# Layer-norm statistics and group sums of the first block moved between engines in a two-block kernel

### Which function is being tuned?

```python
x = L0_attn_X                                    # (16, 512, 128), float32
x = x + 0.5 * _L0_ffn_ref(_layernorm(x), kernel, bias, a, b)   # int4-rounded kernel, plus a @ b, plus bias
x = x + _L0_attn_ref(_layernorm(x), W_Q, W_K, W_V, W_G, W_O, gn_weight, gn_bias)
x = x + 0.5 * _L0_ffn_ref(_layernorm(x), kernel, bias, a, b)
x = x + 0.5 * _L1_ffn_ref(_layernorm(x), w_router, W1, b1, W2, b2)      # best half of the tokens only
x = x + _L1_attn_ref(_layernorm(x), Wq, Wk, Wv, Wg, Wo, gnorm_w)
x = x + 0.5 * _L1_ffn_ref(_layernorm(x), w_router, W1, b1, W2, b2)
...
# _L0_attn_ref: 8 heads of 16; scores = (Q K^T) * decay, causal, no softmax; Y = scores V
mu = Y.mean(-1, keepdims=True)                   # over the 16 elements of a head
var = Y.var(-1, keepdims=True)
Yn = ((Y - mu) / jnp.sqrt(var + EPS)).reshape(b, s, h * dv) * gn_weight + gn_bias
gate = X @ W_G
gate = gate * jax.nn.sigmoid(gate)
return gate * Yn @ W_O
```

### What does the change do?

The stream x1 carries a column ahead for the squares and one behind for its mean, and is formed without its mean: the FFN's weights, the low-rank factor and the bias are centred ahead, and the input's mean is taken out of `xb` (on VectorE in lane 0, on ScalarE in lane 1). The variance of x1 comes from ScalarE's squares (`ss_ret`) in the place of VectorE's `var_ret`, and GpSimd's `x1c` is gone. In the first block the attention's output is transposed first; ScalarE squares it in the token layout (`ysq`), and VectorE sums the squares of each head in the place of TensorE's `sums`. The bias moves from the first load to the masks, which go from ScalarE's queue to SyncE's; the value weights are centred after lane 0's x1; `up0` is issued as two halves; the numbers of warm-up products and the order of the lanes are others.

```diff
-WARM = (7, 5, 1)
-WARM_STEPS = {("carry", A, 0): 1, ("gturn", A, 0): 3, ("hturn", A, 0): 6, ("gturn", B, 0): 5,
-              ("up0", B, 0): 1, ("hturn", B, 1): 1, ("up0", B, 1): 3}
+WARM = (8, 4, 2)
+WARM_STEPS = {("turn", A, 0): 8, ("gturn", A, 0): 3, ("wo", A, 0): 2, ("hturn", A, 0): 4,
+              ("qk", A, 1): 2, ("qk", B, 0): 2, ("gturn", B, 0): 6, ("hturn", B, 0): 1,
+              ("up0", B, 0): 1}
...
-    "vector": ("x1 var_ret q k gate mask0 mask1 heads roots t2 norm0 norm1 x2 x3 h srep rank weigh x4",
+    "vector": ("x1 q k gate mask0 mask1 heads roots t2 norm0 norm1 x2 x3 h srep rank weigh x4",
                "q k gate um mask0 mask1 heads t2 norm0 norm1 x2 h srep rank weigh x4"),
-    "scalar": ("xt_ret v tanh qt kt um centre1 y centre2 gt xt_f2 ss_mod xt_mod act0 act1 tanh_w act2 act3 base",
+    "scalar": ("spread xt_ret ss_ret v tanh qt kt um centre1 y ysq centre2 gt xt_f2 ss_mod xt_mod act0 act1 tanh_w act2 act3 base",
                "xt_ret ss_ret v qt kt tanh sq gt ss_mod xt_mod base act0 act1 tanh_w act2 act3"),
-    "gpsimd": ("xb root_f1 root_ret x1c um_sum gw gb late x2b root_f2 root_mod scales",
+    "gpsimd": ("xb root_f1 root_ret um_sum gw gb late x2b root_f2 root_mod scales",
...
-        lead = sb("lead", [P, 4, P])
-        kern_s, cen, ident, bias_b = (lead[:, n, :] for n in range(4))
-        masks = sb("masks", [P, P + 2 + H0])
-        tri, hm, heads_s = masks[:, 0:P], masks[:, P:P + 2], masks[:, P + 2:]
+        lead = sb("lead", [P, 3, P])
+        kern_s, cen, ident = (lead[:, n, :] for n in range(3))
+        masks = sb("masks", [P, 2 * P + 2 + H0])
+        bias_b, tri, hm, heads_s = masks[:, 0:P], masks[:, P:2 * P], masks[:, 2 * P:2 * P + 2], masks[:, 2 * P + 2:]
...
+                load(masks[:], masks_d, "mask_in")
...
-            nc.tensor.transpose(bank(1, 0, 0, P), peaks[:], ident).then_inc(s["peaks_t"], 1)
-            pe.wait_ge(s["lora_in"], 16)
-            nc.tensor.matmul(bank(1, 1, 0, P), fab_s[:, 0:P], fab_s[:, P:2 * P], start=True, stop=True).then_inc(s["lora"], 1)
-            warm_up(WARM[1])
+            nc.tensor.transpose(bank(1, 0, 0, P), amax[:, 0:1].to_broadcast((P, P)), ident).then_inc(s["peaks_t"], 1)
+            pe.wait_ge(s["lora"], 1)
+            nc.tensor.matmul(bank(1, 3, 0, P), fab_s[:, 0:P], fab_s[:, P:2 * P], start=True, stop=False)
+            warm_up(WARM[1], 0, 3)
             pe.wait_ge(s["w_raw"], 1)
-            nc.tensor.matmul(bank(1, 3, 0, P), cen, w_ffn[:], start=True, stop=True).then_inc(s["cen_ffn"], 1)
+            nc.tensor.matmul(bank(1, 3, 0, P), cen, w_ffn[:, 0:P], start=False, stop=True).then_inc(s["cen_ffn"], 1)
             warm_up(WARM[2])
...
-                    tilewise_halves(b, (2, 3), xtin[b][:].rearrange("p (j n) -> p j n", j=NT), w_ffn[:], P, "ffn")
-                    if b == 0:
-
-                        pe.wait_ge(s["qkvg_in"], 16)
-                        pe.wait_ge(s["w_value"], 1)
-                        nc.tensor.matmul(bank(1, 0), cen, w_qkvg[:].rearrange("p a n -> p (a n)"), start=True, stop=True) \
-                            .then_inc(s["cen_qkvg"], 1)
+                    tilewise_halves(b, (2, 3), xtin[b][:].rearrange("p (j n) -> p j n", j=NT), w_ffn[:], W, "ffn")
+                    pe.wait_ge(s["w_value" if b else "qkvg_in"], 1 if b else 16)
+                    nc.tensor.matmul(bank(1, b, 0, 2 * P), cen, w_qkvg[:, 2 * b:2 * b + 2, :].rearrange("p a n -> p (a n)"),
+                                     start=True, stop=True).then_inc(s["cen_qkvg"], 1)
...
-                elif step == "sums":
-
-                    wait(pe, "sq", b, 1)
-                    wait(pe, "yt", b, 1)
-                    pe.wait_ge(s["mask_in"], 16)
-                    for j in range(NT):
-                        mm = nc.tensor.matmul(bank(b, 0, j * H0, H0), sq[b][:, j * P:(j + 1) * P], heads_s, start=True,
-                                              stop=True, skip_group_check=True)
-                    mm.then_inc(s["sums", b], 1)
...
-                    wait(pe, "xt", b, 2 * TURNS["mod", blk])
-                    up(b, 0, 2)
+                    for half in range(2):
+                        wait(pe, "xt", b, 2 * TURNS["mod", blk] - 1 + half)
+                        mm = nc.tensor.matmul(bank(b, 2, half * 2 * P, 2 * P), w1_s[:, 0, :],
+                                              xt[b][:, 2 * half:2 * half + 2, :].rearrange("p j n -> p (j n)"), start=True, stop=True,
+                                              skip_group_check=True)
+                    mm.then_inc(s["up", b], 1)
...
+            def spread(b):
+                wait(act, "mean", b, 1)
+                wait(act, "xb", b, 1)
+                for j in range(NT):
+                    nc.scalar.activation(xb[b][:, j, 0:P], xb[b][:, j, 0:P], ACT.Identity, bias=mv[b][:, 0, j:j + 1]) \
+                        .then_inc(s["xc", b], 1)
+
+
+            def queries_keys():
+                act.wait_ge(s["cen_qkvg"], 1)
+                nc.scalar.copy(w_qkvg[:, 0:2, :].rearrange("p a n -> p (a n)"), bank(1, 0, 0, 2 * P)).then_inc(s["w_qkvg"], 1)
+
+            def values_gates():
+                act.wait_ge(s["cen_qkvg"], 2)
+                nc.scalar.copy(w_qkvg[:, 2, :], bank(1, 1, 0, P))
+                nc.scalar.activation(w_qkvg[:, 3, :], bank(1, 1, P, P), ACT.Copy, scale=GATE_SIZE).then_inc(s["w_qkvg"], 1)
...
-                    nc.scalar.activation(chunks(sq[b][:, 0:S]), y, ACT.Square).then_inc(s["sq", b], 1)
                     nc.scalar.copy(chunks(yt[b][:]), y).then_inc(s["yt", b], 1)
+                elif step == "ysq":
+                    for half in range(2):
+                        wait(act, "ytok", b, half + 1)
+                        nc.scalar.activation(sq[b][:, 2 * half * P:2 * (half + 1) * P], bank(b, 2 + half, 0, 2 * P), ACT.Square) \
+                            .then_inc(s["sq", b], 1)
...
-                    for j in range(NT):
-                        square(b, x4, j, ve_ret, "ve_ret", "x", NT + j + 1)
+                    act.wait_ge(s["const"], 4)
+                    for j in range(NT):
+                        square(b, (x1, x4)[blk], j, ve_ret, "ve_ret", "x", NT * blk + j + 1)
...
-                elif step == "x1c":
-                    wait(pool, "mean", b, 1)
-                    wait(pool, "x", b, NT)
-                    nc.gpsimd.tensor_tensor(x1c[b][:, :, 0:P], x1[b][:], x1c[b][:, :, P:W].to_broadcast((P, NT, P)), ALU.add) \
-                        .then_inc(s["x1c", b], 1)
...
+            def spread_mean(b):
+                total = mv[b][:, 0, :]
+                dve.wait_ge(s["w_bias"], 1)
+                nc.vector.tensor_scalar(xb[b][:, :, P:W], total.rearrange("p (j a) -> p j a", a=1), -0.5, bias_c[:, P:W],
+                                        ALU.mult, ALU.add)
+                nc.vector.tensor_scalar(total, total, -0.5, None, ALU.mult).then_inc(s["mean", b], 1)
+                if b == 0:
+                    wait(dve, "mean", b, 1)
...
+            dve.wait_ge(s["lora_in"], 16)
+            ordered(nc.vector.tensor_reduce(amax[0:E0, 3:4], fab_s[:, 0:P], AX.X, ALU.add))
+            ordered(nc.vector.tensor_scalar(amax[0:E0, 3:4], amax[0:E0, 3:4], -1.0 / P, None, ALU.mult))
+            nc.vector.tensor_scalar(fab_s[:, 0:P], fab_s[:, 0:P], amax[0:E0, 3:4], None, ALU.add).then_inc(s["lora"], 1)
...
+            variance(0, xin[0], ve[0], "ve", mean=True)
+            for j in range(NT):
+                ins = nc.vector.scalar_tensor_tensor(xb[0][:, j, 0:P], xin[0][:, j, :], mv[0][:, 0, j:j + 1], bias_c[:, 0:P],
+                                                     ALU.add, ALU.add)
+            ins.then_inc(s["xb", 0], 1)
+
+            def centre_values():
+                dve.wait_ge(s["qkvg_in"], 16)
+                wv = w_qkvg[:, 2, :].rearrange("p (h e) -> p h e", h=H0)
+                ordered(nc.vector.tensor_reduce(vmean[:], wv, AX.X, ALU.add))
+                ordered(nc.vector.tensor_scalar(vmean[:], vmean[:], -1.0 / E0, None, ALU.mult))
+                nc.vector.tensor_tensor(wv, wv, vmean[:].rearrange("p (h a) -> p h a", a=1).to_broadcast((P, H0, E0)), ALU.add) \
+                    .then_inc(s["w_value"], 1)
...
                     if b > 0:
+                        centre_values()
                         wait(dve, "x_in", b, 16)
-                        variance(b, xin[b], ve[b], "ve")
-                    wait(dve, "xb", b, 1)
-                    if b == 0:
-                        dve.wait_ge(s["rstd_first"], 1)
+                        variance(b, xin[b], ve[b], "ve", mean=True)
+                    dve.wait_ge(s["const"], 4)
                     for j in range(NT):
                         if j % 2 == 0:
                             wait(dve, "ffn", b, j // 2 + 1)
-                        if j == (2 if b == 0 else 0):
+                        if j == 0:
                             wait(dve, "rstd", b, NORMS["f1", A])
```

(134 more changed lines are left out.)

13 lines of the change are left out of this document (3 added, 10 removed), and 2 rows, old and new, of the table STEPS.

### What does the profiler show before the change?

The page is one execution under the profiler, slowest core; times in us unless marked ns, Lnnn a source line. Parts: engine busy times, 40 slices in busy tenths (PEclk is TensorE's granted clock), DMA queues, the critical chain, the costliest instruction groups (busy, mean ns, idle before and its releaser), DMA issues.

```text
span 124.5 us, 4178 instructions; the slowest of 8 cores (122.6 to 124.5 us)
## 1 busy us (share of the span) xinstructions
PE 109.0 (88%) x1700; PEld 84.7 (68%) x1700; DVE 86.6 (70%) x278; ACT 68.1 (55%) x220; POOL 50.4 (40%) x88
## 2 busy tenths in 40 slices
PE   5974979689877996999999999998879969999990
PEld 2342969577736782679796699896649826994690
DVE  5479869998596359776659709798566398742851
ACT  4000327929993687379557593507662392928510
POOL 4148091299589722035354002574504564050000
PEclk9999999999998699999999999999999999999999
DMA  3999996000000000000000000000000000000022
GB/s 86 202 298 303 294 285 254 0 5 5 8 0 8 0 5 0 0 0 5 0 3 0 0 5 0 5 5 3 0 5 0 5 0 0 5 0 0 3 84 84
DMA packets 2501, 6.12 MB, mean 49 GB/s; under 512 B 289, under 2 KB 1074, under 8 KB 2354
## 3 DMA queue, kind: packets, MB, share of 16 engines
q1 hardware_dynamic: 2306, 5.77, 15.5%
q10 hardware_dynamic: 176, 0.09, 0.4%
HBM read 5.33 MB, written 0.52 MB: 47 GB/s over the span
## 4 chain that ended last, share of the span: by engine, by line
PE 62%; DVE 15%; issue 7%; DMA 5%; ACT 4%; POOL 3%; SPq 0%; DVEq 0%; POOLq 0%
PE ps L385 12%; PE ps L372 12%; PE ps L276 7%; DMA xin<-in_x 5%; PE ps L257 4%; PE ps L266 4%; PE ps L365 3%; PE ps L526 3%; PE ps L341 3%; DVE work L969 2%; PE ps L438 2%; PE ps L501 2%; PE ps L329 2%; PE ps L249 2%; DVE work L958 2%
## 5 line engine op out<-in xcount | busy, mean ns | idle before, releaser
L372 PE MATMUL ps<-xt,mid 128*128 128x512 f32 x32 | 15.6, 600 | 1.6 <-ACT xt L617 1.6
L764 ACT ACTIVATE work<-ps,mid 128x512 f32<-128x512 f32 x16 | 10.8, 692 | 4.4 <-PE ps L372 4.1
L792 POOL TENSOR_TENSOR rstd<-ve,mhalf 128x4 f32<-128x4 f32 x7 | 7.1, 1019 | 14.9 <-ACT sq L644 11.8
L644 ACT ACTIVATE sq<-x 128x129 f32<-128x129 f32 x32 | 9.6, 304 | 5.8 <-DVE x L950 5.5
L617 ACT COPY xt<-ps 128x256 f32<-128x256 f32 x16 | 5.5, 379 | 11.7 <-PE ps L257 11.5
L395 PE MATMUL ps<-ones_b 128*128 128x512 bf16 x33 | 10.3, 433 | 1.6 <-POOL ones_b L806 1.3
L276 PE MATMUL ps<-late,xt 128*128 128x256 f32 (+1 forms) x48 | 9.9, 348 | 0.9 <-ACT vv L666 0.9
L801 POOL TENSOR_TENSOR um<-um 128x96 f32<-128x96 f32 (+1 forms) x4 | 2.0, 490 | 20.6 <-DVE um L1042 14.2
L1139 DVE SCALAR_TENSOR_TENSOR above<-ps,own,mid 128x512 bf16<-128x512 f32 (+3 forms) x16 | 7.8, 548 | 2.6 <-PE ps L564 2.6
L276 PEld LDWEIGHTS ps<-late,xt 128*128 128x128 f32 x48 | 7.8, 190 | 2.3 <-issue 1.6
L372 PEld LDWEIGHTS ps<-xt,mid 128*128 128x128 f32 x32 | 5.4, 190 | 5.4 <-issue 5.4
(11 more groups left out here) (198 smaller groups left out, 272.1 us busy)
## 6 DMA issues: line engine op xcount, KB each, us to landing
rot<-in_rot SPq DMA_DIRECT2D x2, 512.0 KB, 9.6
rot<-in_rot SPq DMA_DIRECT2D x1, 1024.0 KB, 14.8
mid<-in_mid SPq DMA_DIRECT2D x1, 834.0 KB
late<-in_late SPq DMA_DIRECT2D x1, 512.5 KB, 12.7
xin<-in_x SPq DMA_DIRECT2D x2, 256.0 KB, 7.2
xtin<-in_xt SPq DMA_DIRECT2D x2, 256.0 KB, 7.4
out_x<-xin SPq DMA_DIRECT2D x4, 128.0 KB, 1.7
lead<-in_lead SPq DMA_DIRECT2D x1, 256.0 KB, 3.2
```

What stands on the lines that cost most here:

```text
L372: nc.tensor.matmul(bank(b, k), w1_s[:, f, :], xt[b][:].rearrange("p j n -> p (j n)"), start=True, stop=True) \
L644: ins = nc.scalar.activation(sq[b][:, j * W:(j + 1) * W], src[b][:, j, 0:W], ACT.Square, accum_out=dst[b][:, j:j + 1])
L764: nc.scalar.activation(hid[b][:, f, :], bank(b, 2 - f % 2), ACT.Gelu_apprx_tanh, bias=b1_s[:, f:f + 1]).then_inc(s["act", b], 1)
L792: nc.gpsimd.tensor_tensor(rstd[b][:], ve[b][:], mhalf[:, 0:NT], ALU.pow).then_inc(s["rstd", b], 1)
```

### How long did it take before?

| what | value |
|---|---|
| time, median of 3 runs | 125.69 us (125.44 to 136.68) |
| the profiled execution's own time | 126.25 us |
| its span, slowest core (all cores) | 124.5 us (122.6 to 124.5) |
| TensorE busy | 109.0 us (88%) |
| VectorE busy | 86.6 us (70%) |
| ScalarE busy | 68.1 us (55%) |
| GpSimd busy | 50.4 us (40%) |
| the chain that ended last | TensorE 62%, VectorE 15%, issue 7%, DMA 5%, ScalarE 4%, GpSimd 3% |

### What happened to the run time?

Slower: a run takes 1.6% more time than it did.

The changed kernel is slower: the ratio to the kernel before is 1.0159, with a 95% interval of 1.0096 to 1.0222, about 2.0 us. Its undisturbed executions took 127.84 to 128.00 us; the plain medians of all executions (128.58 us, and 131.25 us before) hold some in which one half of the chip was disturbed, and the ratios and times told here leave those out. The prediction of 123.6 us, with 125.5 us as the upper end, missed, and on the wrong side.

What follows compares the result with a forecast made beforehand. The prediction took VectorE to set the pace where the change acts. Its terms, -1.3 - 0.3 + 0 - 0.5, summed to about -2.1 us, so 123.6 us, with a range of 122.0 to 125.5 us.

Steps and rivals of the forecast that it cites:

- moved TensorE work: On TensorE: extra warm-up products fall mostly into idle time, no cost counted; losing a 1.04 us sum per lane gives perhaps nothing.
- lane 0's own start: Start of lane 0's x1: about even, as VectorE forms xb there but a single variance replaces two halves.
- Lane 1's x1 1.3 us earlier: Start of lane 1's x1: about 1.3 us earlier with the first variance off VectorE, less the new mean steps' cost.
- whatever the new mean steps eat: Deduction from the 1.3 us gain at lane 1's x1 for the new mean steps; no size given.
- 0.3 us from the second variance: Lane 1's variance off VectorE: 1.6 us possible, 0.3 us counted, as busy ScalarE takes the squares and lane 1's mean.
- the prediction's way to the other side: First 35 us: ScalarE becomes the pace, VectorE's reductions delay lane 1's masks; about 126.5 us, no chance of its own.
- The group sums: TensorE loses 1.04 us per lane; waiting squares and VectorE's reductions add about 0.5 us per lane; counted as 0.
- up0 in halves: up0 no longer waits for the second copy of 0.37 us: about 0.25 us gained in each of two places.

### Why was the prediction wrong?

Two causes made the loss of 2.0 us, both in block A. TensorE's clock fell to half on more cores, and holding it brought back 1.3 us; VectorE stalled on GpSimd in two places, and taking both stalls out brought back 1.0 us with the clock held (with the clock left as it was about 0.7 us, which the intervals do not set apart from nothing). In the prediction's terms three steps failed: moved TensorE work was counted as free, lane 0's own start was said to stay even, and lane 1's x1 was to start 1.3 us earlier.

**The cause with the largest single gain: TensorE's clock.** The prediction treated extra and moved TensorE work as free where it falls in idle time, and had no term for the clock. The changed kernel leaves TensorE idle for longer between 30 and 50 us (13.95 us busy against 16.53 us, on cores with a full clock), and the granted clock fell to half on six of eight cores in the profile, on three of them twice; the three with two falls span 126.0 to 126.2 us, the two with none 124.1 and 124.4 us. With 16 unread products put into that idle time every core kept its clock in the profile, and the kernel went from 1.016 to 1.005 times the time before, 1.3 of the 2.0 us. The other way round, ten such products taken out of the kernel before made it 2.5% slower, with a fallen clock on all cores. The Trainium skill, TensorE: Matmul & The Clock Gate, section What's actually happening, says that the gate goes by how busy the array has been; the traces agree, as the clock held with the 16 products more and fell on all cores with the ten products fewer. One core of eight sets the time, so it is enough that some cores fall late in block A: the four whose clock fell between 47 and 53 us lost about 1.2 to 2.1 us each. Which part of the change lets the clock fall stays open: with the group sums back on TensorE, and GpSimd made to wait, the clock still fell on every core, at 127.56 us.

**The second cause: VectorE stalls on GpSimd.** Lane 0's own start was said to stay even, with xb (the input plus the bias, without its mean) formed on VectorE. It moved from 10.0 to 11.5 us: the first of VectorE's four steps for xb held until GpSimd's xb of lane 1, begun at the same moment, was done, 1.29 us later. With that collision out it still started 0.7 us later than before: VectorE now waits for the bias, which ScalarE has to centre first (0.89 us on core 0), and then forms xb (1.14 us undisturbed by GpSimd). In the same way the last norm addition met GpSimd's multiplication for the gate (gw) on five cores: 1.37 instead of 0.53 us. It is VectorE that came late: by the medians of the cores the addition starts at 36.2 instead of 35.3 us, the multiplication at 36.1 instead of 35.8 us. With the 16 products in, making GpSimd wait in both places took the ratio from 1.005 to 0.997, 1.0 us. The Trainium skill, SBUF — State Buffer, section Who interferes with whom, says that a VectorE instruction with two SBUF inputs contends with a GpSimd instruction that reads SBUF; both stalled steps are of that form, and the mask step, which has one of its inputs in PSUM, ran beside GpSimd's gw on core 3 in its usual 1.21 us.

**Lane 1's x1 1.3 us earlier: did not happen.** It started 0.6 us later, and with GpSimd made to wait in both places 0.1 us earlier. From lane 0's x1 to lane 1's the time did shrink, from 5.5 to 4.7 us, so 0.8 us of the 1.3 us were there, but lane 0's late start took them back. The variance that left VectorE was replaced by the centring of the value weights, which now stands between the lanes (0.82 us from 12.85 us on core 0), by the two mean steps, and by a wait of VectorE of 1.10 us for the root and for ScalarE's mean removal. The prediction named "whatever the new mean steps eat" and gave it nothing.

**0.3 us from the second variance: did not happen.** With GpSimd made to wait, lane 0's first mask starts at 24.75 us against 24.55 us before. On core 0 of the changed kernel VectorE was free there, and waited 1.84 us for the scores; the chain runs through ScalarE from 18.3 to 24.4 us, with 1.16 us of squares on it. That ScalarE would become the pace was the prediction's way to the other side; it is right in kind for this stretch; no run measured its price by itself.

**The group sums: neutral on lane 0's chain, as predicted.** VectorE sums the squares of each head in place of a product on TensorE. From the end of lane 0's attention to the scaled sums it took 2.27 us before (29.82 to 32.09 us, core 3) and 2.34 us after (29.92 to 32.26 us, core 0).

**up0 in halves: right in sign, its share not isolated.** up0, the first product of the routed FFN, no longer waits for the second of two copies, which was to give 0.25 us in each of two places. From the first copy to ScalarE's first step on the product, in lane 0 of block A, it took 2.11 us before (47.38 to 49.49 us, core 0) and 1.70 us after (49.10 to 50.80 us, core 6). From lane 0's first h to the end the changed kernel with the 16 products takes 74.35 us; before it was 74.6 to 75.1 us on cores 0 to 3 and 75.5 to 75.8 us on cores 4 to 7, whose clock dipped to 0.81 near 74 us. That is about 0.5 us less than on cores 0 to 3, but the warm-up products of block B changed too, and no run puts up0 back alone.

So with the clock held and GpSimd made to wait the changed kernel is level with the kernel before (0.3 us less, within its interval), and not 2.1 us faster. Part of that comes from a better clock than the kernel before has, where about two cores in five have a granted clock below 0.997. Cores with a granted clock of 0.997 or more can be compared directly: in the executions behind these times they span 122.8 us before, 123.9 us with the 16 products and 123.1 us with GpSimd made to wait as well (means of 82, 71 and 78 cores). By these means, as an estimate, about 1.1 us of the loss of 2.0 us is a longer chain at equal clock, 0.8 us of it the stalls on GpSimd, and about 0.9 us is what the clock took more than it did before. Which step makes the 0.3 us that are left is not shown; ScalarE's new squares and mean removal are a candidate that no run took out. The kernel before with more warm-up products was not tried.

### What carries over to other kernels?

Work taken off TensorE in a stretch where it already waits can cost time, even work that nobody reads, as the ten products taken out of the kernel before did (2.5%): compare the granted clock of every core before and after, not the slowest core's alone, and fill the new idle time before judging the change. When VectorE gets an elementwise step with both inputs in SBUF, or falls behind its former place, look for a GpSimd step beside it; a step of more than twice its usual length that ends just after GpSimd's is the sign, and an ordering wait that lets VectorE go first gave time back here (1.0 us with the clock held), as GpSimd's results were needed later.

### What did the runs show of the hardware?

The collision was to be seen in the kernel before (timeline of its core 3): the same VectorE subtraction of two SBUF operands took 0.81 us beside GpSimd's xb and 0.16 us without it.

```profile
7.65 1.26 POOL L859 TENSOR_TENSOR xb<-xin,lead 128x512 f32<-128x512 f32 x1 [2.97 <-DMA xin<-in_x]
8.12 0.81 DVE L995 TENSOR_TENSOR mv<-st 128x2 f32<-128x2 f32 x1
...
9.82 0.16 DVE L995 TENSOR_TENSOR mv<-st 128x2 f32<-128x2 f32 x1
```

Cores with the same instructions and in step differ in whether and when their clock falls: in the changed kernel cores 1, 3, 6 and 7 start lane 0's x1 within 0.02 us of one another (11.44 to 11.46 us) and show two, one, no and no fall. Why was not found. And in the changed kernel lane 1's attend, which is issued after ffn2 there, has a gap in its middle on TensorE that no wait of the profile explains, 0.62 to 0.89 us on seven of the eight cores; with the old order of the lanes put back no core shows it. Here it is on core 0 (timeline, TensorE alone):

```profile
44.19 0.79 PE L347 MATMUL ps<-work,va 64*32 64x64 f32 x57
45.86 0.97 PE L347 MATMUL ps<-work,va 64*32 64x64 f32 x71 [0.88 <-issue]
```
